# Mixture-of-experts layer behind a graph layer: experts two eighths later in the turn, and another order of the VectorE work in each eighth

## What was changed

The first expert of a pair begins in eighth 5 of the turn, not 3; the three lags go from 3, 4, 5 to 5, 6, 7. The transposes of the tokens, the logits and the exponentials move by two eighths, the transposed weights and the bias into the turn after. On VectorE the selections of an eighth, the chain of the norm, the probabilities and the combine weights now stand ahead of the low half of the hidden values. The two weighted selections of a group, one operation before, are two.

```diff
--- before.py
+++ after.py
@@ -380,7 +380,7 @@
 
         def added(e):
 
-            return e if e < 3 else e + 1
+            return e if e < 4 else e + 1
 
         def apart(eng):
 
@@ -406,7 +406,7 @@
             turn(NT + 1, (NT + 1) % 2, False, False, True)
 
 
-        UP, DOWN, ADD = 3, 4, 5
+        UP, DOWN, ADD = 5, 6, 7
 
         def table(h):
 
@@ -965,8 +965,9 @@
                 n = columns(b, g)
                 if n > 0:
                     dve.wait_ge(s_eq, SG * b + g + 1)
-                    w = recd[:, q, 1:3, g * J:g * J + n][:, :, None, :].to_broadcast([P, 2, P, n])
-                    v.tensor_tensor(S[:, q, :, g, :, 0:n], equal[:, g, None, :, 0:n].to_broadcast([P, 2, P, n]), w, ALU.mult).then_inc(s_S, 1)
+                    for i in range(2):
+                        ins = v.tensor_tensor(S[:, q, i, g, :, 0:n], equal[:, g, :, 0:n], per_row(b, q, 1 + i, g), ALU.mult)
+                    ins.then_inc(s_S, 1)
 
             def hot_nodes(b, q):
 
@@ -1054,7 +1055,7 @@
 
                 n = len(blocks(t))
                 dve.wait_ge(s_yb, t + 1)
-                dve.wait_ge(s_yacc, (NE + 1) * t + 3)
+                dve.wait_ge(s_yacc, (NE + 1) * t + 4)
                 v.scalar_tensor_tensor(acc[:, q, 0:n, :], ptr[:, 0:n * D].rearrange("p (a d) -> p a d", a=n), fac[:, 10:11], acc[:, q, 0:n, :],
                                        ALU.mult, ALU.add).then_inc(s_yacc, 1)
 
@@ -1136,39 +1137,39 @@
                         take_sum(t * 2 - 1, 1, t - 1)
                     if s == 4 and agg:
                         take_sum(t * 2, 0, t)
-                    select_next()
-                    u, e, old = hidden_at(s, DOWN, t)
-                    if mid if old else exp:
-                        low_hidden(u, e)
                     if s == 3 and ahead:
                         rest_of_hot(t * 2 + 1, 1)
                     if s == 7 and ahead:
                         rest_of_hot(t * 2 + 2, 0)
-                    if mid and s == 0:
+                    select_next()
+                    if mid and s == 1:
                         statistics(t - 1)
+                    if mid and s == 2:
+                        newton(1)
                     if mid and s == 3:
+                        newton(2)
+                        apply_norm(t - 1)
+                    if mid and s == 6:
+                        probabilities(t - 1)
+                        combine(t - 1, 1 - q)
+                    while now[1] < len(todo) and todo[now[1]][0] <= s:
+                        select_next()
+                    u, e, old = hidden_at(s, DOWN, t)
+                    if mid if old else exp:
+                        low_hidden(u, e)
+                    if mid and s == 3:
+                        residual(t - 1, 1 - q)
+                    if mid and s == 5:
                         top_logit(t - 1)
-                        residual(t - 1, 1 - q)
-                    if mid and s == 4:
-                        probabilities(t - 1)
-                    if mid and s == 6:
-                        low_weights(t - 1)
+                    if exp and s == 1:
+                        low_weights(t - 2)
+                    if exp and s == 3:
+                        add_bias(t - 2, q)
                     u, e, old = hidden_at(s, ADD, t)
                     if mid if old else exp:
                         add_expert(u, q if not old else 1 - q, e)
-                    if mid and s == 7:
-                        add_bias(t - 1, 1 - q)
-                    if mid and s == 0:
-                        newton(1)
-                    if mid and s == 1:
-                        newton(2)
-                        apply_norm(t - 1)
-                    if mid and s == 2:
+                    if mid and s == 4:
                         low_tokens(t - 1, 1 - q)
-                    if mid and s == 4:
-                        combine(t - 1, 1 - q)
-                    while now[1] < len(todo) and todo[now[1]][0] <= s:
-                        select_next()
             turns(dve, turn)
 
         @block.scalar
@@ -1304,20 +1305,20 @@
             def turn(t, q, agg, mid, exp):
                 ahead = agg and not last_pair(t)
                 for s in range(NE):
-                    if mid and s == 2:
+                    if mid and s == 4:
                         copy_tokens(t - 1, 1 - q)
-                    if mid and s == 3:
+                    if mid and s == 5:
                         copy_logits(t - 1)
                     if ahead and s == 2:
                         round_hot(t * 2 + 1, 1)
                     if ahead and s == 6:
                         round_hot(t * 2 + 2, 0)
-                    if mid and s == 5:
-                        copy_weights(t - 1)
+                    if exp and s == 0:
+                        copy_weights(t - 2)
                     u, e, old = hidden_at(s, UP, t)
                     if mid if old else exp:
                         hidden(u, e)
-                    if mid and s == 3:
+                    if mid and s == 5:
                         exponentials(t - 1)
             turns(act, turn)
 
@@ -1457,7 +1458,7 @@
 
             def transpose_tokens(t):
                 pe.wait_ge(s_x2, t + 1)
-                wait(pe, s_yacc, (NE + 1) * (t - 1) + 4)
+                wait(pe, s_yacc, (NE + 1) * (t - 1) + 5)
                 for i in blocks(t):
                     for c in range(KC):
                         ins = t_.transpose(ptr[:, c * 2 * P + i * P:c * 2 * P + (i + 1) * P], x2[:, i, c * P:(c + 1) * P], ident[:, :])
@@ -1530,12 +1531,12 @@
             def turn(t, q, agg, mid, exp):
                 ahead = agg and not last_pair(t)
                 for s in range(NE):
-                    if mid and s == 2:
+                    if mid and s == 4:
                         transpose_tokens(t - 1)
-                    if mid and s == 5:
-                        transpose_weights(t - 1, 1 - q)
-                    if mid and s == 6:
-                        bias(t - 1)
+                    if exp and s == 0:
+                        transpose_weights(t - 2, q)
+                    if exp and s == 2:
+                        bias(t - 2)
                     if agg and s < 4:
                         aggregate(t * 2, 0, s)
                     elif ahead:
```

## The computation

```python
# x: 3125 x 256, 50,000 edges (src, dst), 8 experts of 256 x 256, two per token
h   = layernorm(x) @ gnn_w
x   = x + segment_sum(edge_weight[:, None] * h[dst], src, 3125) + gnn_b
tok = layernorm(x)
p, e = top_k(softmax(tok @ router_w.T), 2)
p   = p / p.sum(-1)                       # combine[n, e] = p, else 0
y   = tok
for e in range(8):
    y = y + combine[:, e:e+1] * (gelu(tok @ w1[e] + b1[e]) @ w2[e] + b2[e])
out = x + y
```

## Baseline

| what | value |
|---|---|
| median of three runs | 796.95 us (795.67 to 798.19) |
| profiled execution, its own time | 798.52 us |
| span of the profiled execution | 796.8 us |
| busy: TensorE matmul / VectorE / ScalarE / GpSimd | 602.8 / 552.4 / 332.8 / 463.5 us |
| mean granted clock of TensorE | 0.858 of full speed |

### Its profile

The page is one execution under the profiler, slowest core; times in us unless marked ns, Lnnn a source line. Parts: engine busy times, 40 slices in busy tenths (PEclk is TensorE's granted clock), DMA queues, the critical chain, the costliest instruction groups (busy, mean ns, idle before and its releaser), DMA issues.

```text
span 796.8 us, 14328 instructions
## 1 busy us (share of the span) xinstructions
PE 602.8 (76%) x4699; PEld 482.0 (60%) x4699; DVE 552.4 (69%) x1522; ACT 332.8 (42%) x679; POOL 463.5 (58%) x465
## 2 busy tenths in 40 slices
PE   3586757751658787888888778887878798888785
PEld 2221645640325676876777666776767687777673
DVE  8899969684444576765767576774757776776564
ACT  1692424434002434443524435353344445354564
POOL 5430488885777775765766666757557576672000
PEclk9665779885565998989999999989999999999997
DMA  9700011110333332333233222333233333231000
GB/s 258 219 1 1 20 44 46 39 40 20 101 107 101 98 103 81 95 88 88 86 94 86 87 84 84 93 94 87 73 87 93 86 95 95 85 101 40 14 1 17
DMA packets 45856, 62.36 MB, mean 78 GB/s; under 512 B 19771, under 2 KB 34728, under 8 KB 45800
## 3 DMA queue, kind: packets, MB, share of 16 engines
q0 software_dynamic: 18352, 46.26, 20.1%
q1 hardware_dynamic: 25634, 15.25, 6.8%
q10 hardware_dynamic: 1814, 0.20, 0.2%
HBM read 53.79 MB, written 7.89 MB: 77 GB/s over the span
## 4 chain that ended last, share of the span: by engine, by line
PE 33%; DVE 25%; issue 15%; POOL 11%; ACT 10%; DMA 4%; DVEq 1%; SPq 0%; ACTq 0%; POOLq 0%
PE ph L1498 11%; PE pagg L1425 10%; POOL rec_scratch L618 9%; DVE wide L1083 4%; PE py L1515 4%; ACT xt L1302 3%; DVE posf L814 3%; ACT xt L1297 3%; DMA stage<-h_scratch,gidx 3%; PE pagg L1437 2%; POOL stage L643 2%; ACT L1283 2%; DVE stage L969 2%; PE pmisc L1331 1%; PE pmisc L1472 1%
## 5 line engine op out<-in xcount | busy, mean ns | idle before, releaser
L643 POOL DMA_INDIRECT stage<-h_scratch,gidx x342 | 354.2, 1036 | 182.3 <-PE pagg L1425 90.0
L1297 ACT ACTIVATE xt<-ph,b1T,fac 128x256 f32<-128x256 f32 (+1 forms) x208 | 103.5, 547 | 197.0 <-PE ph L1498 196.7
L1425 PE MATMUL pagg<-stage 128*128 128x256 f16 x1026 | 162.7, 311 | 18.6 <-DMA stage<-h_scratch,gidx 17.5
L1071 DVE SCALAR_TENSOR_TENSOR xt<-xt,fac 128x512 f16<-128x512 f32 (+1 forms) x104 | 74.5, 716 | 128.7 <-ACT xt L1302 127.4
L1515 PE MATMUL py<-w1s,xt 128*128 128x256 f16 (+1 forms) x1200 | 151.8, 277 | 9.7 <-DVE xt L1071 9.4
L1498 PE MATMUL ph<-xt,w1p 128*128 128x256 f16 (+1 forms) x1248 | 156.2, 278 | 0.0
L1425 PEld LDWEIGHTS pagg<-stage 128*128 128x128 f16 x1026 | 118.2, 121 | 48.0 <-issue 22.8
L1515 PEld LDWEIGHTS py<-w1s,xt 128*128 128x128 f16 (+1 forms) x1200 | 118.1, 100 | 27.3 <-issue 8.5
L1498 PEld LDWEIGHTS ph<-xt,w1p 128*128 128x128 f16 x1248 | 122.8, 103 | 19.3 <-issue 1.4
L618 POOL DMA_INDIRECT rec_scratch<-cellrow,placeof x56 | 80.3, 1434 | 61.0 <-ACT cellrow L1212 44.2
L1083 DVE SCALAR_TENSOR_TENSOR wide<-py,comb,wide 128x256 f32<-128x256 f32 (+1 forms) x200 | 87.5, 477 | 3.6 <-PE py L1515 0.8
(11 more groups left out here) (275 smaller groups left out, 708.4 us busy)
## 6 DMA issues: line engine op xcount, KB each, us to landing
stage<-h_scratch,gidx POOLq DMA_INDIRECT x342, 2.8
xt<-in_x SPq DMA_DIRECT2D x1, 3072.0 KB
h_scratch<-hs SPq DMA_DIRECT2D x24, 128.0 KB, 1.7
out<-wide SPq DMA_DIRECT2D x12, 256.0 KB, 2.2
w1s<-in_L_ffn_w SPq DMA_DIRECT2D x1, 2048.0 KB, 12.8
w2s<-in_L_ffn_w SPq DMA_DIRECT2D x1, 2048.0 KB, 10.5
rec_scratch<-w1p POOLq DMA_DIRECT2D x1, 929.0 KB, 10.4
rec_scratch<-cellrow,placeof POOLq DMA_INDIRECT x56
```

The source lines that it names most:

```text
L643: pool.indirect_dma_start(G[:, c, :, :].rearrange("p s d -> p (s d)"), None, h_dram[:, :], bass.IndirectOffsetOnAxis(ap=gidx[:, q, c:c + 1 ...
L1071: v.scalar_tensor_tensor(hp[:, e % 2, 1, :, 0:n], hT[:, e % 2, :, 0:n], fac[:, 5:6], hp[:, e % 2, 0, :, 0:n], ALU.mult, ALU.subtract).then ...
L1297: ins = a.activation(hT[:, e % 2, m, 0:n], ph[e % 2][:, m * 2 * P:m * 2 * P + n], ACT.Gelu, bias=b1T[:, e * KC + m:e * KC + m + 1], scale= ...
L1425: ins = t.matmul(psum, lhsT=weights[s], rhs=rows[:, r, :], start=(first and n == 0), stop=(last and n == len(PARTS) - 1))
```

## Expected

TensorE was taken to bound the loop at 43.8 us a turn; 57 us won over eleven turns less 5.9 us of tail gave 746 us, and a third off the gain for VectorE gave 763 us, between 742 and 790.

## Measured

Run time went down by 5.0%.

The changed kernel took 756.99 us (median, 756.03 to 760.78) where the kernel before took 797.57 us: a ratio of 0.9495, interval 0.9449 to 0.9542.

What follows compares the result with a forecast made beforehand.

Steps and rivals of the forecast that it cites:

- three waits of TensorE: TensorE in the loop: waits for combine weights, normalised tokens and the low half of the weights all go, 6.9 us a turn.
- new wait of some 3 us: Second matmul group of eighth 6: routing ahead of the low hidden values waits for ScalarE's exponentials, some 3 us.
- 1.3 us of clock: TensorE behind the new wait in eighth 6: slower matmuls lose 1.3 us.
- 2.6 us were reckoned: TensorE before the change: slow matmuls after the two long waits of a turn, 2.6 us, to be won back.
- The net of 5.2 us: Each full turn: 9.5 us won, less the new wait and its clock loss; 57 us over eleven turns.
- two more full-width eighths in the tail: After the last aggregation: two more full-width eighths, each two matmul groups of 1.47 us, cost 5.9 us.
- the third of the gain: Loop: a third of the gain taken off because VectorE becomes nearly as tight as TensorE, moving 746 to 763 us.
- The sum without that third: Whole kernel: 57 us won in the loop, 5.9 us lost in the tail, giving 746 us.
- the split selections: VectorE: splitting the two weighted selections of a group into separate operations counts as nothing.
- The rival: Eighth 3: Newton steps and normalisation ahead of the low half stall it like eighth 6; about 817 us, slower 0.13.

## Afterwards

### Why the time fell, and why less than it could

A turn of the loop has eight steps, the eighths; each engine works through its own list of them. The main cause is the distance between VectorE's work on the combine weights and its readers on TensorE. Before, TensorE transposed the weights in the eighth after VectorE had made them, and multiplied the bias in the same eighth in which VectorE made the low half of the transposed weights; between 300 and 640 us it stood 23.2 and 13.3 us for the two. With these readers moved to later eighths alone, nothing else changed, the kernel took 732.32 us instead of 795.37 us (ratio 0.9201, 0.9143 to 0.9259). That is 63 us, more than the 41 us of the whole change. The rest of the change takes 25 us back, and that is the difference of a loss and a gain.

The loss is the routing. Probabilities and combine weights stand ahead of the low half of the hidden values, wait 3.64 us for the exponentials, and TensorE waits 3.4 us with them, once a turn. With the routing behind the low half the changed kernel took 707.0 us, 50 us less. ScalarE has its share: the table load ahead of the exponentials takes 1.28 us, from 469.96 to 471.25 us. The Trainium skill, "ScalarE: Activation LUTs", section "What ACT_TABLE_LOAD costs", gives 1283 ns for the load, which the trace bears out, and a drain of some 1380 ns with it, which the trace does not show: the exponential starts as the load ends.

The gain is the shift of the experts by two eighths and the new order of VectorE's work together, and neither alone. On top of the later readers, with the routing behind the low half, the new order without the shift gave nothing (732.2 against 732.3 us), and the shift with the order of before gave nothing (736.3 us); both together gave 25 us (707.0 us). The two fail alone for different reasons. With the new order and without the shift TensorE waits for low halves, 32.0 us from 300 to 640 us: the chain of the norm makes one late by 1.2 us, and behind the routing comes an eighth with 2.1 us of selections (454.56 to 456.63 us in its trace), where TensorE waits 2.4 us. With the order of before, GpSimd sets the pace, with the shift and without it: its gathers stand back to back, never more than 0.3 us apart, 246 in 340 us. That is 1.38 us each, and the 28 of a turn make 38.7 us, where turns of 38.5 and 38.8 us were measured. TensorE also waits for the norm there (11.8 us from 300 to 640 us with the shift), but the gathers do not wait for it. With the shift and the new order the gathers stand back to back as well, but are shorter: 264 in 340 us, 1.29 us each, and a turn took 36.5 us. Why a gather takes longer with the order of before, no run shows.

The prediction was 763 us for a measured 757 us, inside its range. Point by point:

- That three waits of TensorE would go, 6.9 us a turn: right. None of the three is left, and only the low half of the hidden values ends a wait, 30.4 us from 300 to 640 us, where all waits on VectorE came to 57.8 us before.
- That eighth 6 would get a new wait of some 3 us behind exponentials and routing: right, 3.4 us.
- That this wait would cost 1.3 us of clock: too little. In one turn three matmul groups behind it took 2.74, 2.77 and 1.93 us for 1.47 us each, 3.0 us more; in another, at 557.88 us, the first took 2.74 us and the second only 1.53 us. For the waits of before 1.3 us was nearer: behind one of 2.93 us twelve matmuls took 2.77 us and the next twelve 1.55 us. The mean matmul from 300 to 640 us was 282.2/2311 = 122 ns before, 309.6/2615 = 118 ns after, and 330.37/2948 = 112 ns in the kernel with the routing behind the low half, at a granted clock of 1.00. Over some 310 matmuls a turn the clock so cost about 3.1 us before, where 2.6 us were reckoned, and 2.0 us after, where 1.3 us were; the net, 1.1 us, was near the 1.3 us forecast.
- The net of 5.2 us in each of eleven full turns: nearly right in ten of them. From the start of turn 2 to that of turn 12 a turn went from 45.0 us (279.35 to 729.33 us) to 40.3 us (281.00 to 683.96 us), 4.7 us. The first two turns together gave 1.9 us.
- That two more full-width eighths in the tail cost 5.9 us: about right. With the shift against without it, the tail was 4.7 us longer with the routing ahead of the low half, and (706.7 - 639.5) - (725.2 - 663.7) = 5.7 us with it behind. Against the kernel before the tail grew by 2.8 us only.
- The step that failed is the third of the gain, 17 us, taken off because VectorE would be nearly as tight as TensorE. VectorE was busy 269.1 of 340 us, and with the routing in another place it did the same work at 300.5 of 340 us in turns of 36.5 us. The sum without that third, 746 us, was 11 us too low, for other reasons: the loop gave 48.9 us and not 57 us, and the preparation was 3.6 us longer in this trace for no reason of the change, while the tail grew 3.1 us less than forecast. So it is in part luck that 763 us came so near: a term that did not come stood in for a shortfall elsewhere.
- That the split selections count as nothing: open. With the one joined operation the kernel took 760.25 us, and the intervals touch.
- The rival, a stall in eighth 3 behind the norm: it did not come with the shift. With the shift undone it came in eighth 1, where the norm then lies, as 1.2 us; room for the norm is a part of what the two eighths are for.

The prediction also held the three waits for one thing. It did not see that two of them could be had without the shift and without the new order, and so without the new wait.

### What to carry to other kernels

In a pipeline of engines that each work strictly in order, first list each wait on the bounding engine with its reader, and move the reader behind one more group of work that is ready; an edit of a few lines brought 63 us here. Work put ahead of a short operation that the bounding engine reads must not itself wait for a third engine: the same routing, behind that operation instead of ahead of it, was worth 50 us. And when a wait goes, look at what stands in the eighth behind it; it may only move there. Then look for the next bound: in the fastest kernel here the long waits of TensorE are gone, and GpSimd's gathers fill the turn, back to back.

### What the runs showed of the hardware

- Short waits left TensorE's clock alone, the longest did not. In the kernel with the shift and VectorE's order of before, whose waits were at most 1.8 us, the granted clock from 300 to 640 us was 1.00; in the changed kernel, with one wait of 3.4 us a turn, it was 0.93. Twelve matmuls took 1.47 us ahead of that wait and 2.74 us behind it, near the double: the two levels of 2.4 and 1.2 GHz. The Trainium skill, "TensorE: Matmul & The Clock Gate", section "Part 1: The HAM clock gate", says that the gate passes either half or all of the clock; the trace agrees with these 2.74 and 1.47 us. So one wait costs twice, and taking away the last long one gave more than its own length: the turn went from 40.3 to 36.5 us, 3.8 us for a wait of 3.4 us. Between the two, both were seen: without the shift and with the routing behind the low half, twelve matmuls took 2.32 us behind a wait of 2.38 us (at 457.43 us), and 1.48 us behind one of 2.33 us at the same place of the turn before (at 418.92 us).
- GpSimd's gathers took 265.4/246 = 1.08 us each in both kernels with VectorE's order of before and the later readers, and 0.98 to 1.00 us in the changed kernel (236.8/237) and in the one with the routing behind the low half (259.9/264). The median is 0.946 us in all four; single long gathers raise the mean, of up to 2.4 and 2.2 us in the first two and 1.5 and 1.7 us in the last two. The trace does not show why. With 0.30 us between two, 28 gathers of the median length would take 35 us, an estimate of the shortest turn with this many gathers.
